# Loading wk ahead of the second block of x, with the K products of the first block ahead of the second block's transposes

**Profiler page.** The page is one execution under the profiler, slowest core; times in us unless marked ns, Lnnn a source line. Parts: engine busy times, 40 slices in busy tenths (PEclk is TensorE's granted clock), DMA queues, the critical chain, the costliest instruction groups (busy, mean ns, idle before and its releaser), DMA issues.

```text
span 92.9 us, 1483 instructions; the slowest of 8 cores (91.1 to 92.9 us)
## 1 busy us (share of the span) xinstructions
PE 78.1 (84%) x530; PEld 59.5 (64%) x531; DVE 70.6 (76%) x167; ACT 49.6 (53%) x92; POOL 28.1 (30%) x45
## 2 busy tenths in 40 slices
PE   4994999999996999999979879969999999985000
PEld 1351998898794576733654376629999999974000
DVE  4616989978669999880999965889999998435930
ACT  5013545439999699967798275935512321443100
POOL 7950089300499999442900000000000000000000
PEclk9999999999999999999999999999999999999655
DMA  0989999999899999971000000000000000000030
GB/s 6 249 170 308 341 340 302 339 349 318 319 369 340 324 362 343 372 279 49 0 0 0 0 0 7 0 0 0 0 0 0 0 7 0 0 0 0 0 116 0
DMA packets 2599, 13.02 MB, mean 140 GB/s; under 512 B 288, under 2 KB 800, under 8 KB 1696
## 3 DMA queue, kind: packets, MB, share of 16 engines
q1 hardware_dynamic: 2448, 12.80, 42.4%
q10 hardware_dynamic: 144, 0.13, 0.4%
HBM read 12.66 MB, written 0.26 MB: 139 GB/s over the span
## 4 chain that ended last, share of the span: by engine, by line
PE 60%; ACT 18%; DVE 7%; DMA 6%; issue 2%; SPq 1%; DVEq 0%; ACTq 0%
PE ps L972 16%; PE ps L739 10%; DMA x<-x 6%; PE ps L988 6%; PE ps L861 6%; PE ps L878 6%; ACT guh L386 4%; PE ps L734 3%; ACT guh_late L386 3%; PE ps L831 3%; ACT qT L400 2%; PE ps L766 2%; ACT probs L450 2%; PE ps L900 2%; PE ps L867 2%
## 5 line engine op out<-in xcount | busy, mean ns | idle before, releaser
L355 POOL TENSOR_TENSOR gul<-gu_raw,guh 128x256 fp32r<-128x256 f32 x24 | 17.4, 768 | 11.6 <-ACT guh L386 11.6
L596 DVE TENSOR_REDUCE mx<-ps 128x1 f32<-128x512 f32 (+3 forms) x24 | 13.3, 593 | 2.3 <-PE ps L839 2.0
L450 ACT ACTIVATE probs<-ps 128x384 f32<-128x384 f32 (+1 forms) x24 | 11.7, 531 | 2.7 <-PE ps L867 2.6
L861 PE MATMUL ps<-qT,kT 128*128 128x256 f32 (+2 forms) x32 | 10.9, 393 | 0.1
L782 PE MATMUL ps<-warm 128*128 128x512 bf16 x31 | 8.9, 439 | 1.4 <-POOL warm L322 1.3
L831 PE MATMUL ps<-kT,qT 128*128 128x512 f32 (+2 forms) x24 | 9.0, 396 | 0.3 <-ACT qT L400 0.2
L861 PEld LDWEIGHTS ps<-qT,kT 128*128 128x128 f32 x32 | 5.4, 190 | 3.5 <-ACT probs L450 2.3
L972 PE MATMUL ps<-gul,x2h 128*128 128x384 f32 (+2 forms) x32 | 7.6, 319 | 0.0
L613 DVE TENSOR_TENSOR wdl<-wd_raw,wdh 128x1536 fp32r<-128x1536 f32 (+1 forms) x4 | 6.9, 1728 | 0.1
L782 PEld LDWEIGHTS ps<-warm 128*128 128x128 bf16 x32 | 3.4, 110 | 5.5 <-issue 2.1
L386 ACT ACTIVATE guh<-gu_raw 128x768 fp32r<-128x768 f32 x8 | 6.6, 842 | 0.0
(11 more groups left out here) (108 smaller groups left out, 180.8 us busy)
## 6 DMA issues: line engine op xcount, KB each, us to landing
gu_raw<-gu SPq DMA_DIRECT2D x2, 1536.0 KB, 16.4
wd_raw<-wd SPq DMA_DIRECT2D x1, 2816.0 KB, 16.7
gu_raw<-gu SPq DMA_DIRECT2D x1, 1408.0 KB, 24.6
x<-x SPq DMA_DIRECT2D x4, 256.0 KB, 6.1
wq<-wq SPq DMA_DIRECT2D x1, 1024.0 KB, 9.5
wo_raw<-wo SPq DMA_DIRECT2D x1, 1024.0 KB, 21.0
gu_raw<-gu SPq DMA_DIRECT2D x1, 1024.0 KB, 27.5
wk<-wk SPq DMA_DIRECT2D x1, 256.0 KB, 6.2
```

Source lines behind the costliest of these rows:

```text
L355: ins = pool.tensor_tensor(lo[:, cols], raw[:, cols], hi[:, cols], ALU.subtract)
L450: act.activation(probs[half][:, 2 * pair + e, o:end], ps[:, S_BANK[n % len(S_BANK)], 0:end - o], ACT.Exp, scale=float(SCALE)).then_inc(exp ...
L596: dve.tensor_reduce(mx[j][:, qb, heads[0]:heads[-1] + 1], bank(max_bank(u))[:, 0:(qb + 1) * P * len(heads)].rearrange("p (e n) -> p e n", ...
L861: pe.matmul(dst, kT[:, j, e, kb * P:(kb + 1) * P], src, start=(kb < TB - 1), stop=False, skip_group_check=True)
```

**Old kernel.**

| what | value |
|---|---|
| time, median of 3 runs | 94.67 us (94.64 to 94.86) |
| profiled execution: its own time | 94.91 us |
| profiled execution: span of the slowest core | 92.9 us (the cores: 91.1 to 92.9) |
| TensorE busy | 78.1 us, 84% of the span |
| VectorE busy | 70.6 us, 76% |
| ScalarE busy | 49.6 us, 53% |
| DMA x in the chain that ended last | 6% of the span |

**Computes.**

```python
# x: (2, 512, 512); 32 query heads, 8 K/V heads, 16 columns each
def layer(x):
    x = x + layernorm(attention(layernorm(x)))
    return x + layernorm(ffn(layernorm(x)))

def attention(h):
    q = rope(heads(h @ Wq.T))              # Wq 512 x 512
    k, v = rope(heads(h @ Wk.T)), heads(h @ Wv.T)   # Wk, Wv 128 x 512
    probs = softmax(causal(q @ k.T / sqrt(16)))
    return join(probs @ v) @ Wo.T

def ffn(h):                                # hidden size 1376
    inter = silu(h / 128 @ w_gate.T) * (h / 128 @ w_up.T)
    inter_q = trunc(clip(inter * 128, -128, 127))
    return trunc(clip(inter_q @ w_down.T * 128, -128, 127))
```

**Patch.** The load of wk is issued ahead of that of the second block of x (it was behind it). On TensorE the K products of block 0 come ahead of the transposes of block 1 (they were behind them), and between the two stand two warming products instead of three.

```diff
-WARM_LOAD, WARM_WO, WARM_NORM = (17, 3, 0, 0), 2, 10
+WARM_LOAD, WARM_WO, WARM_NORM = (17, 2, 0, 0), 2, 10
...
             sp.dma_start(x[:, 0, :], x_in[0]).then_inc(x_loaded[0], 16)
             sp.dma_start(tab[:, T_EYE:T_END], tables[:, T_EYE:T_END]).then_inc(eye_loaded, 16)
+            sp.dma_start(wk[:, :, :], wk_in).then_inc(wk_loaded, 16)
             sp.dma_start(x[:, 1, :], x_in[1]).then_inc(x_loaded[1], 16)
-            sp.dma_start(wk[:, :, :], wk_in).then_inc(wk_loaded, 16)
             sp.dma_start(x[:, 2, :], x_in[2]).then_inc(x_loaded[2], 16)
...
             pe.wait_ge(warm_ready, 1)
             transpose_x(0)
-            transpose_x(1)
             pe.wait_ge(wk_loaded, 16)
             k_projection(0)
+            transpose_x(1)
             transpose_x(2)
             k_projection(1)
```

**After the run.** Change in run time: +0.70%.

| | before | after |
|---|---|---|
| time, median of 7 runs each | 94.79 us (94.57 to 95.14) | 95.49 us (94.96 to 96.09) |
| ratio, 95% interval | | 1.0070 (1.0036 to 1.0105) |
| span of the profiled slowest core | 92.9 us (core 6) | 93.5 us (core 2) |
| cores of the profiled execution | 91.1 to 92.9 us | 92.0 to 93.5 us |

The kernel became slower by about 0.7 us.

A forecast was written before the change was run, and what follows sets the result against it. Until about 14 us the kernel was taken as bound by x's arrival and VectorE's and TensorE's work on each block. +0.7 us of transfer and -0.1 us of TensorE gave about +0.6 us: 95.25 us, range 94.7 to 95.6 us.

The forecast's parts named there:

- The second block and wk trade landing times: Loads of x and wk: wk, put ahead, lands at 7.6 us and the second block at 8.3 us, 0.7 us later.
- The block's 0.7 us carry through to the last block's transposes: VectorE's centring, with hardly a gap and unchanged block order, passes the 0.7 us later start on to the last block's transposes.
- The first block's K products move into the wait for the second block: TensorE: 1.06 us of products leave the place between second and third blocks' transposes; buys at most 0.1 us.
- one warming product fewer falls into the same wait: TensorE, before the second block's transposes: the dropped warming product falls into the wait for that block; no separate size given.
- Little of the delay is soaked up behind: Later stages: only VectorE's 2.37 us wait for wd might absorb some; the chain runs through TensorE and ScalarE, so little.
- The rival, that the second block lands at a fixed time whatever its place in the queue: Load of x: block still lands at 7.6 us, freed TensorE time gives 0.1 us, making 94.6 us; no separate chance given.

**Why the prediction had the time right and one of its steps wrong.**

The time was forecast as 95.25 us (94.7 to 95.6), 0.58 us over the 94.67 us known then; it measured 95.49 us against 94.79 us, so 0.70 us were lost. **The main cause: the stage that makes K ends with the later of two chains, and the change lengthens both. The second block of x comes later, which by itself costs about 0.5 us (95.29 against 94.78 us with only the loads changed and six warming products in the wait, so that no core's clock fell); and TensorE's own chain from the first block's transposes to the query products grows from 6.04 to 7.35 us, which by itself costs as much (95.34 against 94.86 us with only TensorE's order changed).** Together they lose 0.7 us and not 1.0. With the chain made 0.43 us shorter in the whole change, by leaving the two warming products out, 0.49 us were lost, about the load's share; that points to some 0.2 us that TensorE's order adds on top, an estimate, as the intervals of these kernels overlap.

The steps, one by one:

- *The second block and wk trade landing times: wk at 7.6 us, the block at 8.3 us.* Right: 7.3 and 8.1 us on the slowest core. The Trainium skill, "DMA: Bandwidth & Descriptors", section "Queues, rings and completion order", says that on each DMA engine the descriptors are consumed in ring order, though a later one may finish its write first; on this core the block put behind wk also landed behind it, by 0.8 us.
- *The block's 0.7 us carry through to the last block's transposes.* Right on the slowest core but for the size: 0.53 us of delay stayed 0.53 us to the end. Over the eight cores the second block came 0.80 us later and the last block was centred only 0.34 us later. Before the change five of the eight cores waited for the third block too, so part of the delay fell into a wait that was there anyway. The timeline of one of them before, core 5 on VectorE, shows that wait:

```profile
8.53 0.70 DVE L524 BATCH_NORM_STATS2 stats<-x 128x6 f32<-128x512 f32 x1 [0.71 <-DMA x<-x]
```

- *The first block's K products move into the wait for the second block, which buys up to 0.1 us; one warming product fewer falls into the same wait.* This is the step that failed: it left out that the moved products have a wait of their own, for ScalarE's copy of the first block. The forecast had read one core, on which TensorE waited 1.29 us for the second block. Before the change only three of the eight cores had such a wait (0.66, 0.78 and 1.29 us). What was moved there is longer: on all eight cores after the change TensorE, which goes through its program in order, waits 0.78 us for the copy, runs the K products and the two warming products, and comes to the second block's transposes 2.8 us after the first block's, where it needed 1.08 us before on a core without a wait. On seven of the eight cores the second block had then been centred for 0.6 to 1.8 us. So the step cost about 0.5 us by itself where a gain of 0.1 us was expected, and the two warming products are 0.3 of it: without them, TensorE's order alone took 94.96 against 94.78 us.
- *Little of the delay is soaked up behind.* Right for the late block: from the first query products to VectorE's last step 73.95 us pass on the slowest core, before and after, and the wait for wd shrank by 0.58 us without moving the chain. Not for TensorE's chain: on the core whose query products start last after the change (15.10 us), only 73.50 us pass. There the transposes of k follow 1.97 us behind the query products instead of 2.39, and some 0.4 us of the delay is taken back.
- *The rival, that the second block lands at a fixed time whatever its place in the queue.* It didn't: 8.1 us against 7.6 us.

That the sum came out near the measured time is partly luck, as two errors offset each other: the late block was counted at 0.7 us where it is worth 0.5 us, and TensorE's order at a gain of 0.1 us where it adds a loss of some 0.2 us by the estimate above.

How much of the loss falls to which chain in one execution can't be told from these runs, as it hangs on when the first transposes start on each core. On some cores a third limit stands behind both: the query products wait for the load of wq (0.23 us on one core before the change, 1.04 us on one with only the loads changed), and no run took it by itself. Putting other work into the 0.78 us wait was not tried.

**What to carry to other kernels.**

Before moving a product ahead on an engine that goes in order, look at what covered the copy that it needs: in the old order warming products and the next block's transposes did, in the new one nothing. Read a stage on all cores, not only the slowest: here the slowest core owed its place in part to its end (4.9 us from VectorE's last step on, 4.1 to 4.6 us on the others), and it was the one core where all of the moved work fell into a wait. And where two chains run to the same end, a test that undoes one part shows only the other; shorten each by itself.

**What the runs showed of the hardware that was not expected.**

The 17 warming products at the start take from 5.15 to 6.8 us, from core to core of the seven profiled executions. The weight loads of core 5 before, around the change of pace:

```profile
6.42 0.15 PEld L782 LDWEIGHTS ps<-warm 128*128 128x128 bf16 x1 [0.28 <-issue]
6.85 0.57 PEld L782 LDWEIGHTS ps<-warm 128*128 128x128 bf16 x3 [0.28 <-issue]
```

And those of core 6 before:

```profile
4.29 0.15 PEld L782 LDWEIGHTS ps<-warm 128*128 128x128 bf16 x1 [0.28 <-issue]
4.62 1.61 PEld L782 LDWEIGHTS ps<-warm 128*128 128x128 bf16 x8 [0.19 <-issue]
```

One load stands 0.43 us behind the other as long as the pace is that of 1.2 GHz (512 columns in 0.43 us); in the last row of several loads it is about 0.2 us, the pace of 2.4 GHz. The granted clock of the profile reads 1.00 in all of this stretch, so here the pace has to be read from the loads. Nine of the 17 loads stand ahead of that row on core 6 and 14 on core 5, after the same back-to-back start, and the first block's transposes started at 6.57 and 7.76 us. The Trainium skill, "TensorE: Matmul & The Clock Gate", Part 1, gives 426.7 and 215.7 ns from start to start at 512 columns for the two levels, and says that the number of slow products differs from run to run. The trace agrees with 0.43 and about 0.2 us, and here the number differs from core to core of one execution, with a spread of 1.2 us in when TensorE's real work begins.

The other finding is the clock after a wait. With the load order alone, TensorE on one core stood still for 2.63 us behind its three warming products, and the granted clock read 0.70 and then 0.55 in the 4.4 us after work had begun again, and 1.00 after that. Two other cores of the same execution waited 1.67 and 1.60 us and kept 1.00. With six warming products in the wait no core fell under a mean clock of 0.964, and that kernel lost 0.5 us where the one with three lost 0.7 us.
